# Pair logits turned by a product, and the key state turned by VectorE's blocks and HBM

## What was changed

The turned logits now come from a product of their own: for two chunks at once, ws2 as weights and u as moving operand give the logits with slots on the partitions (turned_logits); VectorE clips them and ScalarE takes the exponential in place, in a buffer for two chunks. The transposes of es are gone. The key state is no longer turned by TensorE: its product (add_states) moves up behind the product okT, ScalarE copies it out, VectorE turns it in 32 by 32 blocks, and four stores and two loads through HBM put it in order as s1. ScalarE issues these stores and loads, the stores before its exponential of prob. The blocks of the turned output are now made after okT in every step, the keys' blocks one step earlier, and scores and project_out come in every step ahead of the last product. In the first step (i = 1) the old place and SyncE's queue are kept. Not shown: GpSimd's low halves of WK and WV, and the scaling and splitting of the dense layer's weights, also wait for the running sums of the next chunk, and scale_row now shares a buffer with hs_raw.

```diff
+        def s_blocks(n):
+            return masked[:, 0:H] if n > 1 else prob
...
+        def store_s(queue, n):
+            queue.wait_ge(s_blocks_made, n)
+            if n > 1:
+                queue.wait_ge(s1_in, 32 * (n - 1))
+            for s in range(4):
+                queue.dma_start(s_dram.rearrange("(b r) (s y) -> s r b y", r=32, s=4)[s],
+                             s_blocks(n)[32 * s:32 * s + 32, :].rearrange("r (b y) -> r b y", b=4)
+                             ).then_inc(s_blocks_out, 16)
+        def load_s(queue, n):
+            queue.wait_ge(s_blocks_out, 64 * n)
+            for h in range(2):
+                queue.dma_start(s1[:, P * h:P * h + P].rearrange("p (s x) -> p s x", x=32),
+                             s_dram.rearrange("p (s h x) -> p h s x", h=2, x=32)[:, h]).then_inc(s1_in, 16)
...
-                if has_state(c):
-                    store_k(carried(u, c))
-                    if not c:
-                        load_k(carried(u, c), c % 2)
-                if i > 1 and not o_late(i, c, last):
-                    store_o(i - 1)
-                if has_state(c) and c:
-                    load_k(carried(u, c), c % 2)
-                if i > 1 and o_late(i, c, last):
+                if i == 1:
+                    store_k(1)
+                    load_k(1, 0)
+                if i > 1:
                     store_o(i - 1)
...
+                if i == 1:
+                    store_s(sp, 1)
+                    load_s(sp, 1)
+                if left and c != CB - 2:
+                    store_k(state_no(i + 1))
+                    load_k(state_no(i + 1), (c + 1) % 2)
...
+            def exp_sT(pair):
+                turned = esT[pair % 2][:, :]
+                act.wait_ge(sT_clipped, pair + 1)
+                act.activation(turned, turned, ACT.Exp).then_inc(esT_made, 1)
...
                 if last and c == 1:
                     act.wait_ge(k_mm, i + 2)
                     w_split(WK, next_raw_in(WK, g))
+                def k_states():
+                    from_bank(state_of(states, 0), state_of(bank_c, 0), states_mm, carried(u, c), k_states_made)
+                if has_state(c) and i > 1:
+                    k_states()
+                    store_s(act, carried(u, c))
                 act.wait_ge(ok_shifted, i)
...
+                if has_state(c) and i > 1:
+                    load_s(act, carried(u, c))
+                if left and c % 2:
+                    exp_sT((n - 1) // 2)
...
                 if left:
+                    round_oT()
                     act.wait_ge(g_mm, n)
                     act.activation(gate[(c + 1) % 2][:, :], bank_g(n)[:, :], ACT.Tanh, scale=0.5).then_inc(th_made, 1)
-                    from_bank(esT[(c + 1) % 2][:, :], esT_acc, esT_mm, n, esT_made)
-                if c < 3:
-                    round_oT()
                 if last and c == 2:
                     w_split(WG, next_raw_in(WG, g))
                 if has_state(c):
-                    act.wait_ge(states_mm, carried(u, c))
-                    copy(state_of(states, 0), state_of(bank_c, 0)).then_inc(k_states_made, 1)
+                    if i == 1:
+                        k_states()
                     act.wait_ge(w2_mm, i)
                     copy(state_of(states, 1), state_of(bank_c, 1)).then_inc(states_made, 1)
-                    from_bank(s1[:, :], s1_acc, s1_mm, carried(u, c), s1_made)
...
+            def clip_turned(pair):
+                dve.wait_ge(sT_mm, pair + 1)
+                dve.tensor_scalar(esT[pair % 2][:, :], bank_e[:, :], CLAMP, -CLAMP, ALU.min, ALU.max
+                                  ).then_inc(sT_clipped, 1)
...
-                dve.wait_ge(esT_made, n)
+                dve.wait_ge(esT_made, (n - 1) // 2 + 1)
                 if first and n == 1:
                     dve.wait_ge(ones_set, 1)
                 for r in range(2):
                     initial = 0.0 if first else cumsT[1 - slot][:, P * r + P - 1:P * r + P]
                     cols = slice(P * r, P * r + P)
-                    dve.tensor_tensor_scan(cumsT[slot][:, cols], ones[:, :], esT_acc[:, cols], initial, ALU.mult, ALU.add
+                    dve.tensor_tensor_scan(cumsT[slot][:, cols], ones[:, :], esT_of(n, r), initial, ALU.mult, ALU.add
                                            ).then_inc(cumsT_made, 1)
...
+                if n > 2:
+                    dve.wait_ge(s_blocks_out, 64 * states_to(n - 1))
...
+            def turn_s_blocks(n):
+                dve.wait_ge(k_states_made, n)
+                if n > 1:
+                    dve.wait_ge(s_blocks_out, 64 * (n - 1))
+                dve.transpose(s_blocks(n).rearrange("p (b h x) -> p h b x", b=4, x=32),
+                              state_of(states, 0).rearrange("p h (b x) -> p h b x", x=32)).then_inc(s_blocks_made, 1)
...
-                if has_state(c):
-                    turn_k_blocks(i, carried(u, c))
                 if last and c == 3:
                     low_half(WG, g * 4 + 4, wg_lo_made, 0)
-                if i > 1 and not o_late(i, c, last):
-                    turn_blocks(i - 1)
...
-                if i > 1 and o_late(i, c, last):
+                if i > 1:
                     turn_blocks(i - 1)
+                if has_state(c) and i > 1:
+                    turn_s_blocks(carried(u, c))
...
-                if c == 3 and left:
-                    lo(per_block(oT_lo), turned_blocks(oT_raw), per_block(oT_hi), oT_hi_made, i - 1, oT_lo_made)
+                if left and c % 2:
+                    clip_turned((n - 1) // 2)
+                if left and c != CB - 2:
+                    turn_k_blocks(n, state_no(n))
...
                 dve.tensor_tensor(pT[:, :], bank_t[:, 0:H], enzT[:, :], ALU.mult).then_inc(pT_made, 1)
+                if i > 1 and left:
+                    lo(per_block(oT_lo), turned_blocks(oT_raw), per_block(oT_hi), oT_hi_made, i - 1, oT_lo_made)
                 if left:
                     make_gate((c + 1) % 2, n)
                     sum_es((c + 1) % 2, n, c == CB - 1)
                 mask_w2(i)
-                if i > 1 and c < 3:
-                    lo(per_block(oT_lo), turned_blocks(oT_raw), per_block(oT_hi), oT_hi_made, i - 1, oT_lo_made)
                 if left:
                     mask_a(n)
+                    if i == 1:
+                        turn_s_blocks(1)
...
-            def turn_es(slot, n):
-                pe.wait_ge(es_made, n)
-                if n > 1:
-                    pe.wait_ge(cumsT_made, 2 * (n - 1))
+            def turned_logits(n, g):
+                pair, _ = half_of(n)
+                if pair:
+                    pe.wait_ge(sT_clipped, pair)
+                at = P * ((n - 1) % CHUNKS)
                 for r in range(2):
-                    mm = pe.transpose(esT_acc[:, P * r:P * r + P], es[slot][:, P * r:P * r + P], ident)
-                mm.then_inc(esT_mm, 1)
+                    mm = pe.matmul(bank_e[:, 2 * P * r:2 * P * r + 2 * P], ws2_part[:, g * H + P * r:g * H + P * r + P],
+                                   u_all[:, at:at + 2 * P], start=True, stop=True)
+                mm.then_inc(sT_mm, 1)
...
-                    pe.wait_ge(s1_made, carried(u, c - 1))
+                    pe.wait_ge(s1_in, 32 * carried(u, c - 1))
...
+                def add_states():
+                    pe.wait_ge(es_made, i)
+                    pe.wait_ge(k_in, 16 * carried(u, c))
+                    if i == 1:
+                        pe.wait_ge(v_made, 2)
+                    for h in range(HG):
+                        acc = bank_c[64 * (h % 2):64 * (h % 2) + 64, 2 * P * (h // 2):2 * P * (h // 2) + 2 * P]
+                        mm = pe.matmul(acc.rearrange("m (e a x) -> m e a x", e=2, x=32),
+                                       es[now][:, M * h:M * h + M], both_of(now, h),
+                                       start=c == 0 and h < 2, stop=True, skip_group_check=True)
+                    mm.then_inc(states_mm, 1)
+                if has_state(c) and i > 1:
+                    add_states()
...
-                    pe.matmul(slots_acc, u_all[:, u_cols], ws2_cols(g, last and c == CB - 1), start=True,
+                    of_group = g + 1 if last and c == CB - 1 else g
+                    pe.matmul(slots_acc, u_all[:, u_cols], ws2_part[:, of_group * H:of_group * H + H], start=True,
                               stop=True).then_inc(s_mm, 1)
+                    if c % 2:
+                        turned_logits(n, of_group)
 
...
+                if i == 1:
+                    add_states()
                 if left:
-                    pe.wait_ge(esT_made, i)
-                    turn_es(nxt, n)
-                if has_state(c):
-                    pe.wait_ge(k_in, 16 * carried(u, c))
-                    if i == 1:
-                        pe.wait_ge(v_made, 2)
-                    for h in range(HG):
-                        acc = bank_c[64 * (h % 2):64 * (h % 2) + 64, 2 * P * (h // 2):2 * P * (h // 2) + 2 * P]
```

(82 more changed lines are left out.)

## The computation

```
q, k = rope(hs @ Wq.T), rope(hs @ Wk.T);  v, g = hs @ Wv.T, hs @ Wg.T
s    = clip(hs @ Ws1.T @ Ws2.T + bs2, -32, 32)        # 64 slots a head
z    = cumlogsumexp(s, over rows);  es, enz = exp(s), exp(-z)
A    = where(mask, q @ k.T * scale, 0)
ok   = enz * (A @ es);  qv = softmax(ok)
W2   = where(mask, (qv * enz) @ es.T, 0);  o = W2 @ v
out  = (rms_norm(o) * g_norm * g * sigmoid(g)) @ Wo.T
x    = layernorm(x + out);  x = layernorm(x + (x @ (W * scale).T + bias))
```

## Where the time went without the edit

| what | value |
|---|---|
| median of 3 runs (lowest to highest) | 1357.0 us (1356.03 to 1358.9) |
| profiled execution, its own time | 1356.1 us |
| span of its core, granted clock | 1354.3 us, 0.999 |
| busy: TensorE, VectorE, ScalarE, GpSimd | 99%, 78%, 29%, 35% |
| chain that ended last: TensorE, VectorE, DMA | 91%, 4%, 2% |
| DMA: packets, share of 16 engines (main queue) | 117759, 33.3% |
| median from issue to landing: stores of turned output, load back | 1.8 us, 2.8 us |

### Its profile

One profiled execution on the slowest core, in us unless ns is written; L12 is line 12 of the kernel. 1 busy time (PEld: TensorE's weight loads), 2 busy tenths in 40 slices (PEclk: granted clock), 3 DMA queues, 4 the chain that ended last, 5 costly groups with the idle time before them and its releaser, 6 DMA issues.

```text
span 1354.3 us, 24125 instructions
## 1 busy us (share of the span) xinstructions
PE 1338.4 (99%) x9476; PEld 1151.9 (85%) x9476; DVE 1051.9 (78%) x1854; ACT 389.4 (29%) x792; POOL 474.4 (35%) x406
## 2 busy tenths in 40 slices
PE   8999999999999999999999999999999999999998
PEld 7888888888888888888888888888888888888776
DVE  7977777787877777778887777778888777778787
ACT  5312212233222221223232122123232122212356
POOL 3332232235333232225433323324523332324355
PEclk9999999999999999999999999999999999999999
DMA  6232323433331333244333323333432232323443
GB/s 233 79 92 74 93 71 95 134 113 126 117 109 55 94 94 95 77 149 140 111 101 93 86 78 94 102 114 106 158 107 87 80 93 71 110 84 106 123 138 120
DMA packets 117759, 142.34 MB, mean 105 GB/s; under 512 B 13073, under 2 KB 70033, under 8 KB 115473
## 3 DMA queue, kind: packets, MB, share of 16 engines
q1 hardware_dynamic: 115344, 136.63, 33.3%
q10 hardware_dynamic: 2304, 4.20, 0.8%
HBM read 90.70 MB, written 50.07 MB: 104 GB/s over the span
## 4 chain that ended last, share of the span: by engine, by line
PE 91%; DVE 4%; DMA 2%; issue 1%; SPq 1%; POOL 0%; ACT 0%; POOLq 0%; DVEq 0%; ACTq 0%
PE bank_kg L1091 13%; PE bank_t L1091 13%; PE bank_qv L1091 13%; PE bank_kg L1111 5%; PE bank_a L1145 5%; PE bank_qv L1111 4%; PE bank_kg L1114 4%; PE bank_qv L1114 4%; PE bank_qv L1113 4%; PE bank_kg L1113 4%; PE bank_wo L1399 4%; PE bank_c L1363 3%; PE bank_wo L1376 3%; PE bank_wo L1275 3%; PE bank_wo L1380 2%; PE bank_wo L1279 1%
## 5 line engine op out<-in xcount | busy, mean ns | idle before, releaser
L581 POOL TENSOR_TENSOR rms<-var,minus_half 128x4 f32<-128x4 f32 x64 | 65.9, 1029 | 489.7 <-DVE var L1066 489.7
L750 ACT ACTIVATE prob<-prob 128x256 f32<-128x256 f32 x64 | 26.7, 418 | 619.1 <-DVE prob L1026 619.1
L1091 PE MATMUL bank_t<-wo_hi,oT 128*128 128x512 f32 x496 | 170.4, 405 | 0.0
L1111 PE MATMUL bank_kg<-hs_hi,w_hi 128*128 128x256 f32 x504 | 147.8, 293 | 0.0
L1114 PE MATMUL bank_kg<-hs_hi,w_lo 128*128 128x256 f32 x504 | 141.0, 280 | 0.0
L1113 PE MATMUL bank_kg<-hs_lo,w_hi 128*128 128x256 f32 x504 | 140.8, 279 | 0.0
L1111 PE MATMUL bank_qv<-hs_hi,w_hi 128*128 128x256 f32 x496 | 140.2, 283 | 0.0
L1113 PE MATMUL bank_qv<-hs_lo,w_hi 128*128 128x256 f32 x496 | 138.6, 279 | 0.0
L1114 PE MATMUL bank_qv<-hs_hi,w_lo 128*128 128x256 f32 x496 | 138.6, 279 | 0.0
L524 POOL TENSOR_TENSOR qT<-rope_a,rope_b 128x512 f32<-128x512 f32 x63 | 81.5, 1294 | 159.5 <-DVE rope_b L835 159.5
L530 POOL TENSOR_TENSOR kT<-rope_a,rope_b 128x512 f32<-128x512 f32 x63 | 81.9, 1300 | 125.6 <-DVE rope_b L835 125.6
(11 more groups left out here) (238 smaller groups left out, 3358.4 us busy)
## 6 DMA issues: line engine op xcount, KB each, us to landing
w_raw<-w_groups SPq DMA_DIRECT2D x16, 1024.0 KB, 7.2
x_scratch<-part SPq DMA_DIRECT2D x64, 256.0 KB, 2.0
hs_raw<-hs_cols SPq DMA_DIRECT2D x63, 256.0 KB, 3.6
o_scratch<-o_turning SPq DMA_DIRECT2D x252, 64.0 KB, 1.8
o_turning<-o_scratch SPq DMA_DIRECT2D x63, 256.0 KB, 2.8
k_scratch<-k_blocks SPq DMA_DIRECT2D x192, 64.0 KB, 1.8
kv<-k_scratch SPq DMA_DIRECT2D x48, 256.0 KB, 2.8
part<-x_scratch SPq DMA_DIRECT2D x48, 256.0 KB, 3.2
```

What stands on the lines that cost most here:

```text
L581: pool.tensor_tensor(rms[:, :], var[:, :], minus_half[:, :], ALU.pow).then_inc(rms_made, 1)
L1091: mm = pe.matmul(dst, x, y, start=start and n == 0, stop=stop and n == 2, **kw)
L1111: pe.matmul(out_cols, w_hi[m][:, w_cols], hi, start=k == 0 and x == 0, stop=False, skip_group_check=True)
```

## On the chip

Change in run time: +0.56%.

The changed kernel takes 1365.5 us (median of 5 runs, 1363.57 to 1369.02) against 1357.0 us before: ratio 1.0056, 95% interval 1.0037 to 1.0076. It is slower, by 8.5 us.

What follows compares the result with a forecast made beforehand. TensorE, 99% busy, was taken to bound the kernel. 20 us saved, 10 us lost in three steps and about 2 us elsewhere were put as a gain of 8 to 12 us of 1357.0: 1348 us, range 1335 to 1362.

Steps and rivals of the forecast that it cites:

- what is removed from TensorE's list is saved: TensorE's list: transposes removed, fewer matmuls added, state-transpose waits gone; a gain of 17 to 24 us, taken as 20.
- The product that replaces the transposes of es: TensorE, every second step: two added matmuls of 256 columns cost about 0.25 us, 32 times, 8 us.
- the copy behind the high part of WK: Three steps: key state's copy waits behind ScalarE's high part of WK, VectorE waits too; 3 to 4 us each, 10 in all.
- the later turned output fits "with little to spare": Turned output, made some 3 us later, is loaded at about 745 us; TensorE wants it at about 747.5.
- The rival in which it comes too late in most steps, 1381 us: Turned output 0.7 us late for its projection in most of 48 steps, costing 34 us; chance of slower overall 0.17.
- about 2 us elsewhere: Unspecified places outside the three WK steps: about 2 us, given without a reason.
- six issues of ScalarE "fit into its idle time": ScalarE ahead of prob: the state's six DMA issues, about 0.45 us each, fit into its idle time.

## Review

### Why the prediction was wrong

**Measured.** 1348 us (1335 to 1362) was forecast, faster with a chance of 0.74; it came out at 1365.5 us, 8.5 us slower.

**The main cause.** The key state's trip (copy by ScalarE, turning by VectorE, four stores to HBM, two loads back) is hidden behind the projections of an ordinary step. A few steps lack these, or have something ahead of the trip in an engine's list, and there TensorE waits. In step 2 TensorE stood 3.3 us for the state and 3.0 us for the keys queued behind it; with that one state turned by TensorE instead, the step fell from 28.23 to 21.11 us and the kernel from 1365.5 to 1357.7 us. With the state's copy ahead of the high part of WK in three steps it took 1353.7 us, with the last state turned by TensorE 1362.7 us. With all three edits it took 1343.7 us, against 1358.5 us before on that chip: some 22 of the 34.6 us that the special batches lose are in these five steps (2, 14, 30, 46 and 63), and the ordinary steps are a gain. The trip is not all of it: with all 48 states turned by TensorE the kernel took 1346.1 us, and its special batches still lost 7.2 us against its ordinary ones, 3.4 us of that in the last batch.

**Right: what is removed from TensorE's list is saved.** The forecast gave 17 to 24 us. An ordinary batch fell from 79.23 to 77.59 us, 26 us over 16 batches, somewhat more than forecast. The product that replaces the transposes of es costs 0.23 us from start to start in every second step, as estimated (0.25 us):

```profile
706.90 0.40 PE L1194 MATMUL bank_e<-u_all,ws_part 128*128 128x256 f32 x2
707.13 0.39 PE L1154 MATMUL bank_qv<-w_hi,hs_hi 128*128 128x512 f32 x1
```

**Right: the copy behind the high part of WK.** In three steps (14, 30, 46) ScalarE copies the state behind its high part of WK, and 3 to 4 us were forecast for each. They took 3.2 us more than before, 3.6 us more than an ordinary step of the changed kernel (23.53 against 19.95 us), and with the order turned round step 14 took 19.95 us.

**Right in ordinary steps: the later turned output fits "with little to spare".** The turned output is made later in the step than before, goes through HBM and was forecast to be back just in time. In an ordinary step its load was issued 3.5 us after the first store and TensorE did not wait for it. The rival in which it comes too late in most steps, 1381 us, did not come about.

**Wrong: "about 2 us elsewhere".** This is the step that failed. The prediction took 20 us as saved, 10 us as lost in the three steps with WK, and put 2 us on all other steps, without a row or a reason. (These terms give 8 us and 1349 us; it put down 8 to 12 us and 1348 us.) The others cost 24 us against an ordinary batch (34.6 us in all, less 10.8 us for the three steps with WK): 9.6 us in the first batch, 7.3 us in the last, 4.6 us around the changes of weights beside the three steps, and 2.3 us behind them. The diff showed the two largest without a trace: in the first step the state's stores and loads stand ahead of the next keys' in SyncE's list, with only a projection of q (2.8 us) between them and the product that needs them; and step 63 has no projections of q and k, and ScalarE's wait for the state's stores stands there ahead of the first normalised rows and of the rounding of the output. The 2.3 us behind the changes of weights lie in steps 18, 34 and 50, 0.8 us each: in step 34 VectorE, which turns the state and also splits new weights there (3.6 us), is late with two inputs of TensorE, by 0.4 and 0.3 us. With TensorE turning the states that step took 20.13 us, not 20.75 us.

**Wrong: six issues of ScalarE "fit into its idle time".** True in an ordinary step, where prob waits for VectorE anyway, and false in step 63. There the four stores were issued from 1275.19 for 1.87 us, and prob began at 1277.10, 1.2 us after VectorE was done with its input (1275.50 and 0.42 us):

```profile
1275.19 1.87 ACTq L386 DMA_DIRECT2D s_scratch<-masked  x4
1277.10 0.42 ACT L795 ACTIVATE prob<-prob 128x256 f32<-128x256 f32 x1 [3.64 <-issue]
```

No wait of TensorE shows that this delay cost anything. What did cost was the landing: the last of these stores landed 3.7 us after its issue, ScalarE stood for it and then issued the loads, and the rounding of the turned output stood behind. The turned output's stores were slow beside them too: its load was issued 5.3 us after the first store, 3.9 us with the last state turned by TensorE. In all, the rounding started 2.2 us later in the step than in that kernel, and TensorE stood 3.2 us for the turned output instead of 1.2 us.

Over the whole kernel the state's stores landed after 1.9 us (median) from ScalarE's queue; the four of the first state, from SyncE's, took 1.6 us. By the Trainium skill (DMA: Bandwidth & Descriptors, "Issuing engines are not separate DMA queues") DMAs issued by different engines run on the same 16 DMA engines, and issuing on several saves only the time to issue. The trace agrees in that ScalarE's queue did not make them land sooner; what the choice moved was whose list they hold up.

**Not foreseen: the clock.** While TensorE stood in step 2 its granted clock fell. Windows of the changed kernel (columns: stretch, busy us of five engines, granted clock, DMA share, GB/s):

```profile
50.00:57.00 7.00, 3.72 (x36) 3.54 (x36) 6.18 (x9) 3.01 (x3) 3.38 (x3) 1.00 0.34 63
57.00:62.00 5.00, 2.00 (x22) 1.43 (x19) 1.04 (x2) 0.00 (x0) 1.81 (x2) 0.57 0.61 174
62.00:66.00 4.00, 4.00 (x25) 3.29 (x22) 1.61 (x2) 0.38 (x1) 0.00 (x0) 0.68 0.47 153
...
1285.00:1289.00 4.00, 3.96 (x12) 3.16 (x13) 4.00 (x6) 0.02 (x1) 0.00 (x0) 0.69 0.01 4
```

The clock was at the lower of its two levels, 1.2 GHz, for most of the stretch from 57 to 62 us, and TensorE was busy from 60.8 us on before it rose again to 2.4 GHz. The eight matmuls of the state's product took 1.91 us to the next product's start (60.81 to 62.72), where they take 0.96 us in step 14; until 64.4 us the matmuls of 256 columns behind them stood 0.21 us apart, then 0.12 us. That is some 0.9 and 0.7 us on top of the waits. With the first state turned by TensorE the stretch from 50 to 66 us ran at 1.00 throughout. The same came in step 63 behind the wait of 3.2 us: 0.69 from 1285 to 1289 us, against 1.00 with the last state turned by TensorE, and 1.6 us for it. By the Trainium skill (TensorE: Matmul & The Clock Gate, "What's actually happening") the clock is gated to half after idleness and released by activity; the trace agrees, with 0.57 in the stretch in which TensorE was busy 2.00 of 5 us.

**What stays open.** The kernel with all states turned by TensorE (1346.1 us) and the one with three edits (1343.7 us) cannot be told apart: their ratios to the kernel before, 0.9915 (0.9899 to 0.9932) and 0.9887 (0.987 to 0.9903), overlap. And of the 4.6 us around the changes of weights only a part is explained; with all states turned by TensorE 2.6 us were still lost in these three batches, so that part needs no trip. In step 15 the high part of WV waited 2.3 us for its load (14.3 us into the step; before it ran 13.8 us into it with no such wait), the rounding of the turned output stood behind it, and TensorE, which now wants that output earlier, waited 1.7 us. Putting the rounding first made it worse, 1347.7 us against 1343.7 us; another remedy was not tried. That the state's stores and the turned output's slow each other in step 63 rests on one trace with them and one without.

### What to carry to other kernels

Before a wait is hidden behind the work of a step, list the steps that are not like the others (the first, those at a change of weights, the last) and check in each what stands ahead of the new instructions in every engine's list and what is left to cover the trip; a trip through HBM that saved 0.18 us a step lost 7 us in one step that could not hide it (step 2), and over the kernel it lost 19 us (1365.5 against 1346.1 us). It is cheap to do the few bad steps the old way: here that and one change of order turned +0.6% into -1.1%. A length-of-step table made from one instruction that runs once a step finds such places, where the sums of the whole span show only that TensorE was busy less.

### What was not expected of the hardware

- Small packets did little harm. ScalarE's queue carried 79008 packets in 6.3% of the engines' time; two loads of 64 KB in pieces of 128 bytes landed in 2.8 us (median), as long as one of 256 KB before. Step 63 is the exception: beside the turned output's stores, with 173 GB/s moving from 1270 to 1277 us, the last store of the state took 3.7 us.
- The thin slack of the turned output is open to chance. In the profiled execution with three edits (1345.9 us, the longest of its four), the stores of step 45 landed after 5.0 us instead of 1.9 us (median), just behind a stretch in which weights were being loaded and 285 GB/s moved, and the step took 22.19 us instead of the changed kernel's 18.83 us. TensorE stood for the output, and the granted clock was 0.66 from 915 to 920 us. The stretch (columns as above) and the chain of waits there:

```profile
895.00:905.00 10.00, 10.00 (x83) 9.02 (x82) 7.95 (x13) 0.98 (x2) 3.35 (x3) 1.00 0.78 285
```
```profile
905.14 5.03 DMA o_scratch<-o_turning
910.19 2.77 DMA o_turning<-o_scratch
...
914.44 4.60 PE bank_t L1171 x12
```

- From 30 to 40 us, ahead of anything that the edits touch, the granted clock was 0.83 in the traces of the changed kernel and of the two edits that leave the first state's trip alone, and 1.00 in those of the kernel before and of all four with the first state turned by TensorE. Each is one execution, and the runs do not say why. Step 1 took 49.1 us before, 49.6 to 50.0 us in those four, and 50.7, 52.1 and 52.7 us in the other three.
